# A load stage with x held still, the context moving in 500-column pieces, and distances sent to their lanes by 120 small DMAs

**Profile.** The page is one execution under the profiler, slowest core; times in us unless marked ns, Lnnn a source line. Parts: engine busy times, 40 slices in busy tenths (PEclk is TensorE's granted clock), DMA queues, the critical chain, the costliest instruction groups (busy, mean ns, idle before and its releaser), DMA issues.

```text
span 325.7 us, 4755 instructions
## 1 busy us (share of the span) xinstructions
PE 242.8 (75%) x1519; PEld 176.8 (54%) x1519; DVE 210.6 (65%) x1047; ACT 149.6 (46%) x356; POOL 26.7 (8%) x34
## 2 busy tenths in 40 slices
PE   7598989998467333000008998999999899999996
PEld 6588989896345011000007993623333677777786
DVE  7269995799999997888888776921221452332122
ACT  6375942468655444000021755966455047434430
POOL 7424450000000100000000000000000000000000
PEclk9679975558785655555558999999999769999999
DMA  6999800700000004200000000000000000000000
GB/s 158 203 204 176 164 1 2 256 5 0 2 0 0 1 0 159 99 1 0 0 1 2 2 3 0 0 2 0 0 3 0 0 0 2 0 1 2 0 2 28
DMA packets 17702, 12.04 MB, mean 37 GB/s; under 512 B 1413, under 2 KB 15502, under 8 KB 17678
## 3 DMA queue, kind: packets, MB, share of 16 engines
q1 hardware_dynamic: 17678, 11.75, 16.0%
HBM read 11.52 MB, written 0.23 MB: 36 GB/s over the span
## 4 chain that ended last, share of the span: by engine, by line
PE 52%; DVE 36%; ACT 5%; issue 4%; DMA 1%; SPq 1%; DVEq 0%
PE ps L919 9%; PE ps L906 8%; DVE region_w L1129 6%; DVE xsq_s L1151 6%; PE ps L659 5%; DVE xsq_s L1145 5%; PE ps L815 5%; PE ps L826 5%; PE ps L751 4%; DVE xsq_s L1144 3%; DVE m_s L1122 3%; PE ps L727 3%; DVE region_x L1106 3%; DVE region_w L1119 2%; DVE region_d L1041 2%
## 5 line engine op out<-in xcount | busy, mean ns | idle before, releaser
L740 PE MATMUL ps<-keys_x,ones 128*100 128x344 f32 x4 | 2.6, 802 | 44.5 <-ACT keys_x L547 44.5
L659 PE MATMUL ps<-xt_s,region_x 128*100 128x56 f32 x240 | 30.0, 292 | 1.8 <-DVE region_d L1041 1.2
L1129 DVE TENSOR_TENSOR_SCAN region_w<-m_s,region_w 128x100 f32<-128x100 f32 x70 | 29.5, 422 | 2.6 <-ACT region_w L517 2.3
L616 ACT ACTIVATE region_x<-ps,b_t 128x448 f32<-128x448 f32 x32 | 20.0, 634 | 23.6 <-PE ps L906 21.2
L919 PEld LDWEIGHTS ps<-region_w,region_x 128*128 128x128 f32 x256 | 29.6, 192 | 2.3 <-issue 2.0
L659 PEld LDWEIGHTS ps<-xt_s,region_x 128*100 128x100 f32 x240 | 29.2, 210 | 2.5 <-ACT region_x L476 2.0
L919 PE MATMUL ps<-region_w,region_x 128*128 128x128 f32 x256 | 29.7, 275 | 0.0
L727 PEld LDWEIGHTS ps<-turn,region_d 101*128 101x128 f32 x140 | 26.9, 284 | 3.1 <-DVE region_d L1041 1.1
L593 ACT ACTIVATE region_d<-ps,d_inv 128x512 f32<-128x512 f32 x32 | 20.2, 685 | 16.5 <-PE ps L815 16.5
L727 PE MATMUL ps<-turn,region_d 101*128 101x100 f32 x140 | 26.7, 368 | 0.9 <-DVE region_d L1041 0.9
L906 PE MATMUL ps<-xt_s,region_x 128*128 128x448 f32 x64 | 25.7, 545 | 0.5 <-ACT xt_s L463 0.5
(11 more groups left out here) (188 smaller groups left out, 496.5 us busy)
## 6 DMA issues: line engine op xcount, KB each, us to landing
ctx_n<-in_ctx_dram SPq DMA_DIRECT2D x7, 720.0 KB
region_x<-in_L_ffn_W_dram SPq DMA_DIRECT2D x1, 2048.0 KB, 9.1
ctx_n<-in_ctx_dram SPq DMA_DIRECT2D x3, 240.0 KB
w_s<-in_L_ffn_w_dram SPq DMA_DIRECT2D x2, 256.0 KB, 5.2
se_n<-n_L_ffn_slot_embeds_dram SPq DMA_DIRECT2D x1, 256.0 KB, 7.2
x_s<-in_x_dram SPq DMA_DIRECT2D x2, 112.0 KB
out_dram<-x_s SPq DMA_DIRECT2D x4, 56.0 KB
ctx_n<-in_ctx_dram SPq DMA_DIRECT2D x7, 30.0 KB
```

Of the source, the lines that this page charges most:

```text
L616: a.activation(tokens(ht_s[:, e % 2, q, :]), bank(n % 3)[:, 0:B * S].rearrange("p (b s) -> p b s", b=B), ACT.Gelu, bias=b1_t[:, n:n + 1]). ...
L659: last = T.matmul(bank(3 + n % 3)[0:N, (c - c0) * S:(c - c0 + 1) * S], ctx_t[:, C * b + c, :], xt_s[:, SP * b:SP * b + S], start=True, sto ...
L1129: v.tensor_tensor_scan(cost[:, s + 1, 1:R], m_s[:, s % 3, :], cost[:, s + 1, 1:R], cost[:, s + 1, 0:1], ALU.min, ALU.add).then_inc(wave_r, 1)
```

**Old kernel.**

- time of the profiled execution: 327.48 us
- its span: 325.7 us
- mean granted TensorE clock: 0.801 of full speed
- TensorE, VectorE, ScalarE busy: 242.8, 210.6, 149.6 us
- GpSimd busy: 26.7 us

**Reference program.**

```python
def _pairwise_euclidean(a, b):                 # per batch: a = context (1500x128), b = layernorm(x) (56x128)
    aa = jnp.sum(a * a, axis=-1)[:, None]
    bb = jnp.sum(b * b, axis=-1)[None, :]
    return jnp.sqrt(jnp.maximum(aa + bb - 2.0 * (a @ b.T), 0.0))
...
def _align_one(small, large):                  # small = context, large = layernorm(x)
    D = _pairwise_euclidean(small, large)      # 1500 x 56
    R = _dtw_cost(D)                           # R[i,j] = D[i,j] + min(R[i-1,j], R[i,j-1], R[i-1,j-1])
    i_idx, j_idx, valid = _backtrack(R, T_small, T_large)
    return jnp.zeros((T_large, d)).at[j_idx].add(small[i_idx] * valid[:, None])
...
x = x + jnp.tanh(g_xattn[0]) * _L0_xattn_ref(ctx_1024, _layernorm(x))        # 8 batches
x = x + jnp.tanh(g_ffn[0])   * _L0_ffn_ref(_layernorm(x), ...)               # soft mixture of slots
x = x + jnp.tanh(g_xattn[1]) * _L1_xattn_ref(_layernorm(x), ctx_1024, ...)   # uses the mean of the context
x = x + jnp.tanh(g_ffn[1])   * _L1_ffn_ref(_layernorm(x), ...)               # top 2 of 8 experts
```

**Change tried.** The context now lies in thirds (TC = 5 chunks, TN = 500 rows) with four neighbouring rows on each of 125 partitions, and is loaded by 24 DMAs on ScalarE's queue. A unit is a third of two batches; there are 12. In each, TensorE turns the rows, ScalarE puts them back in order in `ctx_t`, VectorE squares them, and four products of 500 moving columns build a sum in PSUM: x (times -2) stationary against the context, and ones against its squares. VectorE adds the norm of x as a scalar of the partition, ScalarE takes the square root in place, and then the sync queue sends each chunk's 56 rows of 100 distances to the one lane that owns it, ten DMAs a unit. The wave waits for one third of all of them before each of steps 0, 5 and 10. The products with `turn`, the Relu and the diagonal writes are gone. The mask stage has 12 chunks of 125 rows in place of 15 of 100. The smaller weights are issued behind the 120 new DMAs.

```diff
+    THIRDS = 3
+    TC = C // THIRDS
+    TN = TC * N
+    MP = 125
+    MR = TN // MP
+    MC = THIRDS * MR
+    PAIRS = TT
+    UN = THIRDS * PAIRS
+    RINGC = 4
+    LOAD_SPLIT = 112
...
 # sync queue
-            for b in range(B):
...
-                        sp.dma_start(ctx_n[p0:p1, C * b + size * j:C * b + size * (j + 1), :],
-                                     src[p0:p1, size * j:size * (j + 1), :]).then_inc(part, 16)
...
+            sp.wait_ge(pads, 1)
+            for u in range(UN):
+                t, q = unit(u)
+                sp.wait_ge(root_d, u + 1)
+                for h in range(2):
+                    for c in range(TC * t, TC * t + TC):
+                        at = lane(2 * q + h, c)
+                        sp.dma_start(cost[at:at + 1, 1 + c:1 + c + S, 1:R],
+                                     dist[SP * h:SP * h + S, q, N * c:N * c + N]).then_inc(dist_in[t], 16)
...
 # ScalarE
+            for u in range(UN):
+                t, q = unit(u)
+                src = ctx_in[2 * q:2 * q + 2, TN * t:TN * t + TN, :].rearrange("b (p r) d -> p b (r d)", p=MP)
+                for p0, p1 in ((0, LOAD_SPLIT), (LOAD_SPLIT, MP)):
+                    act.dma_start(ctx_n[p0:p1, 2 * q:2 * q + 2, t, :, :].rearrange("p b r d -> p b (r d)"),
+                                  src[p0:p1, :, :]).then_inc(ctx_part[u], 16)
             act.wait_ge(consts, 4)
...
+            def context_out(u, h):
...
+                if i >= RINGC:
+                    act.wait_ge(square_up, i - RINGC + 1)
+                    act.wait_ge(prod_ps, u - RINGC // 2 + 1)
+                a.activation(ctx_t[:, i % RINGC, :].rearrange("p (n r) -> p r n", r=MR),
+                             bank(CT_BANKS[i % 4])[:, 0:TN].rearrange("p (r n) -> p r n", r=MR), ACT.Copy,
+                             accum_out=csum_g[:, 2 * q + h, t:t + 1]).then_inc(ctx_up, 1)
+            def distance_roots(u):
...
+                a.activation(rows, rows, ACT.Sqrt).then_inc(root_d, 1)
...
+            for u in range(UN):
+                context_out(u, 0)
+                context_out(u, 1)
...
+                if u >= 2:
+                    distance_roots(u - 2)
...
 # TensorE
-            def products(n):
...
-                for c in range(c0, c1):
-                    last = T.matmul(bank(3 + n % 3)[0:N, (c - c0) * S:(c - c0 + 1) * S], ctx_t[:, C * b + c, :],
-                                    xt_s[:, SP * b:SP * b + S], start=True, stop=True)
...
+            def distances(u):
...
+                for h in range(2):
...
+                    T.matmul(dst[SP * h:SP * h + SP, 0:TN], xt_s[:, SP * b:SP * b + SP], ctx_t[:, i % RINGC, :],
+                             start=True, stop=False)
+                for h in range(2):
+                    i = 2 * u + h
+                    pe.wait_ge(square_up, i + 1)
+                    last = T.matmul(dst[SP * h:SP * h + SP, 0:TN], ones[:, 0:SP], squares[:, i % RINGC, :],
+                                    start=False, stop=True)
+                last.then_inc(prod_ps, 1)
...
+            for u in range(UN):
+                transpose_ctx(u, 0)
+                transpose_ctx(u, 1)
...
+                    distances(u - 1)
+            distances(UN - 1)
...
-                    for s in range(s0, s1):
-                        last = T.matmul(bank(n % 3)[:, (s - s0) * N:(s - s0 + 1) * N], prod[0:R, s, :], turn[0:R, :],
-                                        start=True, stop=True)
...
 # VectorE
+                v.tensor_tensor(squares[:, i % RINGC, :], ctx_t[:, i % RINGC, :], ctx_t[:, i % RINGC, :],
+                                ALU.mult).then_inc(square_up, 1)
...
+                v.tensor_scalar(dist[:, q, TN * t:TN * t + TN], bank(PROD_BANKS[u % 2])[:, 0:TN], bb_n[:, q:q + 1], 0.0,
+                                ALU.add, ALU.max).then_inc(bb_up, 1)
...
-                for n in range(ND):
-                    if s == DSPANS[n][0]:
-                        dve.wait_ge(dist_up, n + 1)
+                if s % TC == 0 and s < C:
+                    dve.wait_ge(dist_in[s // TC], 16 * B * TC)
...
-            for c in range(C):
+            for c in range(MC):
                 dve.wait_ge(under_up, c + 1)
```

More of the change, by code:

```diff
@@ L27 @@
 INF = 1e30
-PAD_D2 = 1e35
+PAD_D = 3e17
 def gated_stack(nc, x, ctx_in, g_xattn, g_ffn, gamma_x, gamma_slot, slot_embeds, w1, w2, Wc, bc,
@@ L50, in gated_stack @@
     assert LAST_KEY < 2 * 8192
[L51 to L54, removed]
+    THIRDS = 3
[7 more added lines that the diff above has]
+    RINGC = 4
     DG = 5
-    DSPANS = [(0, 1), (1, DG)] + [(n, n + DG) for n in range(DG, STEPS, DG)]
-    ND = len(DSPANS)
+    LOAD_SPLIT = 112
+    assert MP * MR == TN and THIRDS * TN == L
     SPANS = [(DG * n, DG * n + DG) for n in range(STEPS // DG - 1)] + [(STEPS - DG, STEPS - 2), (STEPS - 2, STEPS)]
@@ L101, in gated_stack @@
         region_d = sb("region_d", [P, STEPS * P])
-        prod = region_d[:, :].rearrange("p (s l) -> p s l", l=P)
-        mask = region_d[:, 0:C * B * SP].rearrange("p (c b s) -> p c b s", c=C, b=B)
+        dist = region_d[:, 0:PAIRS * L].rearrange("p (q n) -> p q n", q=PAIRS)
+        mask = region_d[:, 0:MC * B * SP].rearrange("p (c b s) -> p c b s", c=MC, b=B)
         under = region_d[:, 7680:7680 + 2 * B * S].rearrange("p (r b s) -> p r b s", r=2, b=B)
@@ L153, in gated_stack @@
         keys_x = sb("keys_x", [P, B, S + 1])
-        nrow4 = sb("nrow4", [P, C])
-        row4b = sb("row4b", [P, C])
-        csum_g = sb("csum_g", [P, B, GPB])
+        nrow4 = sb("nrow4", [P, MC])
+        row4b = sb("row4b", [P, MC])
+        csum_g = sb("csum_g", [P, B, THIRDS])
         csum = sb("csum", [P, B])
@@ L206, in gated_stack @@
         small_in = sem("small_in")
[L208 removed]
+        ctx_part = [sem(f"ctx_in{u}") for u in range(UN)]
+        dist_in = [sem(f"dist_in{t}") for t in range(THIRDS)]
         ew1_in = sem("ew1_in")
@@ L228, in gated_stack @@
         prod_ps = sem("prod_ps")
[L229 to L233, removed]
+        square_up = sem("square_up")
+        root_d = sem("root_d")
         wave_m = sem("wave_m")
@@ L322, in spread, with unit @@
             return bank(at)[:, 0:steps * N].rearrange("p (s n) -> p s n", n=N)
[L324 to L328, removed]
+        def unit(u):
+            return u // PAIRS, u % PAIRS
         SMALL_ALL = 16 * 9
         CONSTS = 6
-        SIGN_LAG, EXIT_LAG, WEIGH_LAG = 4, 5, 6
         Z_BANKS, W_BANKS = (3, 4), (6, 7)
+        CT_BANKS, PROD_BANKS = (0, 1, 2, 3), (4, 5)
         def slot_tile(n):
@@ L425, in _ @@
                    allow_small_or_imprecise_dtypes=True).then_inc(pads2, 1)
[L426 to L436, removed]
+            pool.wait_ge(prod_ps, UN)
             g.memset(move_w[:, :, 0:1], 0.0).then_inc(own_side, 1)
-            pool.wait_ge(dist_ps, ND)
-            g.memset(mask[0:N, :, :, S:SP], 0.0).then_inc(pads2, 1)
+            for t in range(THIRDS):
+                pool.wait_ge(dist_in[t], 16 * B * TC)
+            g.memset(mask[0:MP, :, :, S:SP], 0.0).then_inc(pads2, 1)
             pool.wait_ge(exp_ps, 2 * TT)
@@ L470, in _ @@
             roots(1, 1)
[L471 to L503, removed]
+            def context_out(u, h):
+                t, q = unit(u)
+                i = 2 * u + h
+                act.wait_ge(ctx_ps, i + 1)
+                if i >= RINGC:
[4 more added lines that the diff above has]
+                             accum_out=csum_g[:, 2 * q + h, t:t + 1]).then_inc(ctx_up, 1)
@@ new lines, in distance_roots @@
+            def distance_roots(u):
+                t, q = unit(u)
+                act.wait_ge(bb_up, u + 1)
+                rows = dist[:, q, TN * t:TN * t + TN]
+                a.activation(rows, rows, ACT.Sqrt).then_inc(root_d, 1)
+            for u in range(UN):
+                context_out(u, 0)
+                context_out(u, 1)
+                if u == 0:
+                    act.wait_ge(xt_ps, TT)
+                    a.activation(xt_s[:, :], bank(6), ACT.Copy, scale=-2.0).then_inc(xt_up, 2)
+                if u >= 2:
+                    distance_roots(u - 2)
+                if u == 6:
@@ L504, in _ @@
                     act.wait_ge(se_sum, 1)
                     a.activation(se_r[:, :], se_r[:, :], ACT.Sqrt).then_inc(se_root, 1)
[L507 to L520, removed]
+            distance_roots(UN - 2)
@@ L521, in _ @@
+            distance_roots(UN - 1)
+            act.wait_ge(pads2, 1)
+            for n in range(NSP + 2):
+                if n < NSP:
+                    s0, s1 = SPANS[n]
                     act.wait_ge(gap_up, s1)
@@ L523, in _ @@
                     a.activation(rows, rows, ACT.Sign, bias=tiny[:, 0:1]).then_inc(sign_up, 1)
-                if 0 <= n - EXIT_LAG < NSP:
-                    m = n - EXIT_LAG
+                if 0 <= n - 1 < NSP:
+                    m = n - 1
                     s0, s1 = SPANS[m]
@@ L529, in _ @@
                                  ACT.Sign).then_inc(exit_up, 1)
```

(170 more changed lines are left out.)

87 lines of the change are left out of this document (19 added, 68 removed).

**Outcome.** The edit cost 17.2% of the run time.

The change makes the kernel slower: 382.54 us median (382.01 to 385.04, ten runs) against 336.25 us (324.81 to 343.12) before. The ratio is 1.1716 with a 95% interval of 1.1656 to 1.1777. It is more than the quotient of the medians because it leaves out those executions of the kernel before that ran over 1.5% longer than its fastest. The profiled executions, 327.48 and 382.75 us, differ by the same 17%.

What follows compares the result with a forecast made beforehand. The sync queue's 120 small DMAs were to bound step 10: 23 + 52 + 2 = 77 us against 69, 8 us lost, about 3 regained in the mask stage, net 5 slower, 341 us, between 326 and 354.

Steps and rivals of the forecast that it cites:

- the issue of each small DMA: Sync queue in the load stage: 120 small DMAs at 0.43 us each take 52 us, 4.3 a unit.
- its slow end: Context loads hold ScalarE as long as the twelve held the sync queue, 25.73 us, giving some 350 us.
- The start of the queue: Load stage: 24 loads at 0.55 us hold ScalarE until about 14 us; first roots at about 23 us.
- TensorE: Load stage: about 2 us a unit, over 3 with turning at full clock, over 5 at half; just below the queue.
- The landing: End of the small DMAs: 2 us after the 52 us of issue, so last distances land at 77 us.
- The gain behind the wave: Mask stage: a fifth of its chunks fewer, 13 of them having taken 11.57 us, gives back about 3 us.
- The way to the other side: DMAs issue at 0.29 us, TensorE keeps full clock: wave gains 9 us, mask 3, 325 us; over 2% faster 0.27.

**Why the prediction was wrong.**

The forecast was 341 us, 5 us slower, between 326 and 354. The kernel took 382.54 us. The direction and the main mechanism were right: the queue that issues the 120 small DMAs sets the time of step 10 of the wave. The size was not: the last distances were forecast for 77 us, and step 10 started at 131.3.

- **The main cause: the issue of each small DMA.** The prediction took 0.43 us from small loads (HBM to partitions) that the old kernel issued back to back, and so 52 us for 120. Measured, the issue took 0.764 us plus a gap of 0.05, and all of them 98.6 us: 47 us more than forecast, on the path that sets the end, since the queue never caught up. This is the step that failed. About 4 of the 47 us could be read beforehand: the starts of those loads stood 0.47 us apart, which makes 56 us for 120. And the range had no case for a dearer issue, only one for a cheaper (0.29 us); its slow end came from ScalarE's loads. With only one of five small DMAs issued, and the waits for them changed to match, the kernel took 319.7 us, 63 us less. With half of them on GpSimd's queue it took 347.1 us, and with a third of them on ScalarE's 359.3 us, the sync queue keeping its 0.764 us an issue beside either. So with one queue the limit is the issue, not the transfers, and the DMA engines were about 0.12 busy meanwhile. With two queues the transfers became the next limit: the engines were 0.95 to 0.98 busy, and with half on GpSimd's queue the last data came 14 us after the last issue. The Trainium skill, "DMA: Bandwidth & Descriptors", section "Issuing engines are not separate DMA queues", says that issuing from several engines saves only the sequencer's time, which is usually small beside the DMA. The first half agrees with these runs; here that time was not small but set the pace, 0.82 us for 21.9 KB.
- **Why 0.43 us was the wrong row.** A load from HBM into 56 partitions, tried in the place of the small DMAs, took 0.39 us to issue. The same 56 rows from HBM into a single partition took 0.74 us, on-chip partitions to on-chip partitions 0.75 us, and the form of the change 0.764 us. An on-chip source alone is not the reason: the final stores, 56 on-chip partitions to HBM, take 0.39 us in the kernel before. Its trace held no DMA from on-chip memory to on-chip memory and none that gathers rows into one partition. Why these two forms are dear stays open.
- **The start of the queue.** The forecast had ScalarE held until about 14 us by the 24 context loads on its queue, and the first square roots at 23 us. ScalarE was held until 16.5 us, and the first small DMA went out at 30.4 us, 7 us later than forecast. 2.5 us of that is the hold. The copies that put the context back in order took 1.09 us each where the old ones took 0.58, and six of them stand ahead of the first square root in ScalarE's order: 3 us more. The rest was not traced to one cause. With one small DMA in five, moving the 24 context loads back to the sync queue brought another 11.1 us (308.6 against 319.7 us); with all 120 small DMAs this was not tried.
- **TensorE.** The forecast was over 3 us for a unit at the full clock; it took 2.83 us, at a granted clock of 1.00 from 30 to 57.6 us. It would have been no limit had the queue taken the forecast 4.3 us for the ten DMAs of a unit, and was none at the measured 8.2.
- **The landing.** 2 us were forecast; step 10 started 2.3 us after the end of the last issue.
- **The gain behind the wave.** About 3 us were forecast from the mask stage. Its products ran from 181.6 to 194.5 us before and from 242.4 to 253.1 after, 2.2 us less. In all, the stretch behind the last scan was 5.8 us shorter (202.0 against 196.2). Most of the rest goes with TensorE's granted clock in the later stages, 0.94 to 0.95 before (from 225 us on) and 1.00 after (from 253.5 us on) in the profiled executions; that the change itself raised it was not tried.
- **The way to the other side** (all distances there by 60 us, so that the wave gains 9 us and the time is 325 us) had a second fault beside the cheap issue. Without the cost of most small DMAs the wave still began at 59.5 us, against 59.2 before, and step 10 stood at 68.6 us, against 69.6, since VectorE reaches the wave only behind its last piece of the load stage.

The sum over the measured terms: 7.4 us of later start, 46.6 us of issue and 0.3 us of landing turn the forecast of 77 us for the last distances into 131.3, and step 10 stood at 69.6 us before. The 61.7 us lost there, less 0.6 us in steps 10 to 69 and 5.8 us behind the wave, are the 55.3 us between the two spans.

**What to carry to other kernels.**

Where data are redistributed by many small DMAs, count the DMAs, not the bytes, and take the price of one from a DMA of the same form: here 0.76 us of its queue whether it carried 28 or 56 rows, nearly twice what an ordinary load took. Compare that rate with the rate at which the pieces are made (one unit of ten each 2.83 us here, against 8.2 us to send them). A second issuing queue helps, by 35 us here with half of the DMAs on it, but then look at how busy the DMA engines become. Keep long lists of DMA issues off the queue of an engine that has early compute to do, and check in program order what the receiving engine still has to finish before an earlier arrival can help it.

**What the runs showed of the hardware.**

- Two queues of such small DMAs issue in parallel at full pace: 0.764 us on the sync queue and 0.758 us on ScalarE's. GpSimd's queue took 0.518 us for the same shape, less than the others.
- With two queues the transfers become dearer after some microseconds. One queue kept the DMA engines 0.12 busy at 30 GB/s. With the last third of the DMAs on ScalarE's queue they were 0.23 busy at 56 GB/s from 60 to 69 us, and 0.98 busy at 49 GB/s from 72 to 90 us. With half of them on GpSimd's queue it was 0.95 at 44 GB/s, and GpSimd's transfers landed 10.1 us after their issue in the median. What sets this off, and what the engines are busy with, was not tried.
- The Trainium skill, "DMA: Bandwidth & Descriptors", section "Rules for kernel authors", advises to merge small transfers, since below 64 KB mostly overhead is paid. The traces agree where they bear on it: half the rows of a DMA (28 in place of 56) cost the same 764 ns of issue.
- An issue is not cheapest for the smallest DMA. From on-chip memory into one partition, one row took 692 ns, 8 rows 635, 48 rows 592, 28 or 56 rows 764.
- The form of the two sides counts. An issue took 387 ns for 56 rows from HBM into 56 partitions and 384 ns from 56 partitions to HBM, but 742 ns for 56 rows from HBM into one partition and 746 ns from 56 on-chip partitions to the same 56 of another tile.
